# Column sums of W1 as row sums on VectorE, over a second copy of W1

## What was changed

A row-wise copy of W1 for passes 8 and 10 becomes an input of its own (1 MB each, hidden units on the partitions). SyncE loads it behind chunks (4, 2) and (8, 3). VectorE sums its rows in four pieces of 128x512 for each pass. GpSimd's additions and TensorE's products with ones go. Five fillers stand at the first turn, where four alternated with the column sums.

```diff
+COL_PIECES = 4
+COL_AT = [(5, 0), (5, 2), (7, 0), (7, 2), (8, 3), (9, 0), (9, 1), (9, 2)]
+W1T_AFTER = [CHUNKS * 4 + 2, CHUNKS * 8 + 3]
...
             def load_chunk(q):
                 if q >= RAW:
                     wait_low(sp, q - RAW)
-                before, k = divmod(q - RAW, CHUNKS)
-                if before in UNSCALED and k < 2:
-                    sp.wait_ge(w1_added, 2 * UNSCALED.index(before) + k + 1)
...
+            def load_w1_rows(i):
+
+                wait(sp, col_done, COL_PIECES * i)
+                sp.dma_start(W1T[:], w1t[i]).then_inc(w1t_in, 16)
...
+                if q in W1T_AFTER:
+                    load_w1_rows(W1T_AFTER.index(q))
...
-            def add_w1(E):
-
-                wait(pool, col_mm, UNSCALED.index(E))
-                for k in range(2):
-                    q = chunk_no(E, k)
-                    pool.wait_ge(raw_in[q % RAW], 16 * (q // RAW + 1))
-                    src = by_chunk(RAWW[:, q % RAW])
-                    nc.gpsimd.tensor_tensor(W1C[:, 512 * k:512 * (k + 1)], src[:, 0], src[:, 1], ALU.add
-                                            ).then_inc(w1_added, 1)
...
-            add_w1(L2[0])
             pad(C - 1)
...
-            add_w1(L3[0])
             rstd(JOB_L2)
...
+            def column_sum(i, piece):
+
+                dve.wait_ge(w1t_in, 16 * (i + 1))
+                at = slice(HT // COL_PIECES * piece, HT // COL_PIECES * (piece + 1))
+                nc.vector.tensor_reduce(colsum[:, i, at], W1T[:, at], AX.X, ALU.add).then_inc(col_done, 1)
+
             def mean_into_bias(E):

                 i, col = UNSCALED.index(E), column_of(E)
-                dve.wait_ge(col_mm, i + 1)
+                dve.wait_ge(col_done, COL_PIECES * (i + 1))
                 dve.wait_ge(neg_done, job_of(col) + 1)
                 wait(dve, b1s_done, i)
-                nc.vector.tensor_scalar(mean_part[:], COLSUM[:, :, 0], NEG[:, col:col + 1], None, ALU.mult
+                nc.vector.tensor_scalar(mean_part[:], colsum[:, i], NEG[:, col:col + 1], None, ALU.mult
                                         ).then_inc(mean_part_done, 1)
...
                     for weights in splits(E, j, LO_AT):
                         w_lo(*weights)
+                if (E, j) in COL_AT:
+                    column_sum(*divmod(COL_AT.index((E, j)), COL_PIECES))
...
-            def column_sums(E, tiles=range(HT)):
-
-                i = UNSCALED.index(E)
-                pe.wait_ge(w1_added, 2 * (i + 1))
-                wait(pe, b1s_done, i)
-                for t in tiles:
-                    ins = nc.tensor.matmul(COLSUM[:, t], W1C[:, t * PART:(t + 1) * PART], ones2[:], start=t == 0,
-                                           stop=t == HT - 1)
-                if HT - 1 in tiles:
-                    ins.then_inc(col_mm, 1)
...
-                    if E == L3[0] and 3 * j + k < HT // 2:
-                        column_sums(E, range(2 * (3 * j + k), 2 * (3 * j + k) + 2))
...
                 if E in L2:
-                    for t in range(0, HT, 2):
-                        column_sums(E, range(t, t + 2))
+                    for _ in range(5):
                         stay_busy_beside(E)
```

More of the change, by code:

```diff
@@ L111, in halves, with build @@
     return [(slice(HALF * h, HALF * (h + 1)), h if e % 2 == 0 else 1 - h) for h in range(2)]
-def build(nc, x, w, b1, b2, b2own, cw_band, cw_edge, cw_own, cb_own, edge_pairs, out):
+def build(nc, x, w, w1t, b1, b2, b2own, cw_band, cw_edge, cw_own, cb_own, edge_pairs, out):
     with ExitStack() as ctx:
@@ L132, in build @@
         XN = sb("XN", [PART, DC, N])
-        ones2 = sb("ones2", [PART, 2])
         mean_part = sb("mean_part", [PART, HT])
         B1S = sb("B1S", [PART, len(UNSCALED), HT])
-        W1C = sb("W1C", [PART, H])
+        W1T = sb("W1T", [PART, HT, D])
+        colsum = sb("colsum", [PART, len(UNSCALED), HT])
         Xh = sb("Xh", [PART, 2, DC, N], F32R)
@@ L192, in build @@
         WARM = bank("WARM")
-        COLSUM = WARM[:, PART:PART + 2 * HT].rearrange("p (t o) -> p t o", o=2)
         x_in = [sem(f"x_in{i}") for i in range(PAIRS + 1)]
@@ L215, in build @@
         conv_mm, x2_done = sem("conv_mm"), sem("x2_done")
-        w1_added, col_mm, mean_part_done, b1s_done = (sem("w1_added"), sem("col_mm"), sem("mean_part_done"),
+        w1t_in, col_done, mean_part_done, b1s_done = (sem("w1t_in"), sem("col_done"), sem("mean_part_done"),
                                                       sem("b1s_done"))
@@ L357, in _ @@
             nc.gpsimd.memset(half[:], -0.5).then_inc(consts, 1)
-            nc.gpsimd.memset(ones2[:], 1.0).then_inc(consts, 1)
-            pool.wait_ge(consts, 4)
+            pool.wait_ge(consts, 3)
             def rstd(J):
@@ L549, in first_chunk_hi @@
                                      ).then_inc(count, 1)
-            act.wait_ge(consts, 4)
+            act.wait_ge(consts, 3)
             nc.scalar.activation(gelu_table[:], gelu_table[:], ACT.Gelu_apprx_tanh)
@@ L1002, in conv_edges @@
                 ins.then_inc(conv_mm, 1)
-            pe.wait_ge(consts, 4)
+            pe.wait_ge(consts, 3)
             stay_busy(10)
@@ L1068, in weights_of, with rows_of @@
         return np.concatenate([first.reshape(2, PART, WCOLS), second.reshape(2, PART, WCOLS)])
+    def rows_of(w1):
+        return w1.T.reshape(HT, PART, D).transpose(1, 0, 2)
     def inputs_of(core):
@@ L1116, in inputs_of @@
             "w": np.stack([weights_of(of("w1", f, ch), of("w2", f, ch), i % 2) for i, (f, ch) in enumerate(passes)]),
+            "w1t": np.ascontiguousarray(np.stack([rows_of(of("w1", *passes[E])) for E in UNSCALED])),
             "b1": np.ascontiguousarray(np.stack([of("b1", f, ch).reshape(HT, PART).T for f, ch in passes], 1)),
@@ L1131 @@
     out = nc.dram_tensor("out", (2, PART, DC, N), F32, kind="ExternalOutput").ap()
-    build(nc, t["x"], t["w"], t["b1"], t["b2"], t["b2own"], t["cw_band"], t["cw_edge"], t["cw_own"], t["cb_own"],
+    build(nc, t["x"], t["w"], t["w1t"], t["b1"], t["b2"], t["b2own"], t["cw_band"], t["cw_edge"], t["cw_own"], t["cb_own"],
           t["edge_pairs"], out)
```

## The program it belongs to

```python
h = jnp.einsum('bend,edh->benh', x, w1) + b1[None, :, None, :]
h = jax.nn.gelu(h)                      # approximate=False in L3
out = jnp.einsum('benh,ehd->bend', h, w2) + b2[None, :, None, :]
...
x = x + _L0_conv_ref(_gn(x), ...)
x = x + _L1_conv_ref(_gn(x), ...)
x = x + _L2_conv_ref(_gn(x), ...)
x = x + _L3_conv_ref(_gn(x), ...)
```

## Baseline

| | |
|---|---|
| time, median of 3 runs | 181.03 us (180.88 to 196.06) |
| the profiled execution's own time | 179.45 us |
| its span, slowest core | 177.7 us (cores: 175.0 to 177.7) |
| TensorE busy | 171.2 us, 96% |
| VectorE busy | 142.7 us, 80% |
| ScalarE busy | 128.8 us, 72% |
| GpSimd busy | 79.9 us, 45% |
| DMA | 30.09 MB, 169 GB/s |

### One profiled run, no edit

The page is one execution under the profiler, slowest core; times in us unless marked ns, Lnnn a source line. Parts: engine busy times, 40 slices in busy tenths (PEclk is TensorE's granted clock), DMA queues, the critical chain, the costliest instruction groups (busy, mean ns, idle before and its releaser), DMA issues.

```text
span 177.7 us, 3502 instructions; the slowest of 8 cores (175.0 to 177.7 us)
## 1 busy us (share of the span) xinstructions
PE 171.2 (96%) x1308; PEld 166.6 (94%) x1308; DVE 142.7 (80%) x228; ACT 128.8 (72%) x222; POOL 79.9 (45%) x79
## 2 busy tenths in 40 slices
PE   7589999999999999999999999999999999999994
PEld 7489999999999999999999998779999999999993
DVE  0376989969999999899999997786189985689541
ACT  3179969799789889799887894451079979199630
POOL 3079915996059971299430900100069400298000
PEclk9957999999999999999999999996599999999999
DMA  6899999999725995553746554300008660300011
GB/s 140 245 301 368 243 315 333 347 252 346 249 93 130 327 233 212 168 194 118 231 148 206 160 210 121 124 2 0 0 8 238 221 235 13 117 3 4 0 59 59
DMA packets 9793, 30.09 MB, mean 169 GB/s; under 512 B 1632, under 2 KB 2544, under 8 KB 9776
## 3 DMA queue, kind: packets, MB, share of 16 engines
q1 hardware_dynamic: 9776, 29.86, 53.7%
HBM read 29.27 MB, written 0.52 MB: 168 GB/s over the span
## 4 chain that ended last, share of the span: by engine, by line
PE 75%; issue 10%; POOL 8%; DMA 4%; DVE 1%; SPq 0%; ACT 0%; DVEq 0%; POOLq 0%
PE ACC L976 30%; PE G L948 18%; PE CONV L948 15%; PE CONV L991 7%; DMA RAWW<-w 4%; POOL W1C L409 3%; POOL P L440 2%; PE STAT L976 2%; POOL Xl L399 1%; PE ACC L896 1%; PE WARM L917 1%; PE CONV L999 1%; POOL XN L389 1%; POOL RS L364 1%; DVE XN L634 1%
## 5 line engine op out<-in xcount | busy, mean ns | idle before, releaser
L364 POOL TENSOR_TENSOR RS<-VE,half 128x1 f32<-128x1 f32 (+1 forms) x8 | 7.1, 884 | 66.2 <-DVE VE L623 66.2
L679 DVE TENSOR_TENSOR W1l<-RAWW,W1h 128x1024 fp32r<-128x1024 f32 x23 | 33.3, 1450 | 1.9 <-ACT W1h L462 1.4
L679 DVE TENSOR_TENSOR W2l<-RAWW,W2h 128x1024 fp32r<-128x1024 f32 x23 | 29.2, 1270 | 2.0 <-ACT W2h L462 1.9
L976 PE MATMUL ACC<-Hl,W2h 128*128 128x256 f32 x184 | 30.3, 283 | 0.0
L976 PE MATMUL ACC<-Hh,W2h 128*128 128x256 f32 x184 | 30.1, 282 | 0.0
L976 PE MATMUL ACC<-Hh,W2l 128*128 128x256 f32 x184 | 30.0, 282 | 0.0
L462 ACT ACTIVATE W2h<-RAWW 128x1024 fp32r<-128x1024 f32 x23 | 24.1, 1056 | 2.5 <-DMA RAWW<-w 2.5
L976 PEld LDWEIGHTS ACC<-Hl,W2h 128*128 128x128 f32 x184 | 25.4, 188 | 0.3 <-DVE Hl L683 0.2
L976 PEld LDWEIGHTS ACC<-Hh,W2l 128*128 128x128 f32 x184 | 25.4, 188 | 0.0
L976 PEld LDWEIGHTS ACC<-Hh,W2h 128*128 128x128 f32 x184 | 25.4, 188 | 0.0
L462 ACT ACTIVATE W1h<-RAWW 128x1024 fp32r<-128x1024 f32 x23 | 24.1, 1057 | 0.3 <-DMA RAWW<-w 0.2
(11 more groups left out here) (99 smaller groups left out, 327.3 us busy)
## 6 DMA issues: line engine op xcount, KB each, us to landing
RAWW<-w SPq DMA_DIRECT2D x47, 512.0 KB, 4.9
XT<-x SPq DMA_DIRECT2D x3, 512.0 KB, 10.8
P<-cw_band SPq DMA_DIRECT2D x3, 512.0 KB, 10.0
XT<-x SPq DMA_DIRECT2D x2, 256.0 KB, 3.3
RAWW<-w SPq DMA_DIRECT2D x2, 256.0 KB, 6.5
XT<-cw_edge SPq DMA_DIRECT2D x1, 288.0 KB, 4.0
out<-XT SPq DMA_DIRECT2D x1, 256.0 KB, 2.0
out<-XT SPq DMA_DIRECT2D x2, 128.0 KB, 1.7
```

The source lines that it names most:

```text
L364: nc.gpsimd.tensor_tensor(RS[:, s], VE[:, s], half[:, s], ALU.pow).then_inc(rs_done, 1)
L679: nc.vector.tensor_tensor(dst, src, high.bitcast(F32), ALU.subtract).then_inc(wlo, 1)
L976: ins = nc.tensor.matmul(product_of(E, m), w[:, par, TPU * j + i, m * PART:(m + 1) * PART], high[:, u % RING, N * i:N * (i + 1)], start=j ...
```

## On the chip

Run time went up by 3.4%.

The changed kernel is slower: 187.23 us (186.04 to 189.5, 6 runs) against 180.95 us before, a ratio of 1.0338 with a 95% interval of 1.0299 to 1.0377, some 6.1 us. The profiled execution took 186.35 us; its longest span is 184.6 us on core 5.

A forecast was written before the change was run, and what follows sets the result against it. TensorE was taken to set the time, with VectorE also busy 9.88 of 10 us. The terms -1.0 - 0.4 + 0.3 gave -1.1 us, so 179.9 us from 181.03, range 178.0 to 181.8.

The forecast's parts named there:

- the turn into pass 8: First unscaled pass: column sums go, products start 2.1 us earlier but at about half clock, so worth about 1.0 us.
- the turn into pass 10: Second unscaled pass: 1.8 us of TensorE column sums go, but VectorE's deviation waits behind W2's split; gain 0.4 us.
- the row sums: Eight added sums of 128x512 on VectorE, 0.6 us each, four in the full first eight passes; charged 0.3 us.
- The 2 MB more of loads find the queues half idle: Load queues: the added 2 MB meet a share of 0.61; no time was charged in the sum.
- Hidden, as TensorE runs units ahead: First eight passes: most of the four row sums' 2.4 us on VectorE was expected not to reach TensorE.
- GpSimd's additions relieve VectorE: First eight passes: removing GpSimd's additions was to relieve VectorE, supporting the charge of only 0.3 us; no separate size.
- The way to the other side that was named: VectorE's 2.4 us of sums reach TensorE whole, against the 1.4 us gain: 182.0 us; no chance of its own given.

## Afterwards

### Why the prediction was wrong

Forecast was 179.9 us (178.0 to 181.8), a gain of 1.1: 1.0 us won at the turn into pass 8, 0.4 us at the turn into pass 10, 0.3 us lost to the row sums. Measured was a loss of 6.1. The step that failed is the sentence on the loads, "The 2 MB more of loads find the queues half idle": it read the loads as bytes against a mean share of 0.61 and put them at nothing, and left out that the second load has a wait, in one queue with the chunks that come after it.

**The main cause, with its number.** The second 1 MB load of W1 goes into the one buffer of the copy, so it waits for the fourth row sum, which ends at 107.3 us. SyncE issues in order, so no load leaves between 98.7 and 107.3 us. Then the megabyte goes first, the weight chunks of pass 9 and the edge rows of the convolution behind it; the DMA engines are full (share 0.99), and the first chunk is usable at 117.7 us, 10.0 us after its issue. ScalarE, which takes the chunks ahead of the convolution's scaled rows, has stood idle 8.56 us, TensorE stands up to 3.9 us at the convolution, and behind that its clock falls to 0.50. With a second buffer, so that the load waits for nothing, the kernel took 178.69 us, 0.9953 of the kernel before. With the wait kept and the load left out it took 178.17 us, and with the load moved behind the chunks of pass 9 178.72 us. Each takes away the whole loss; the changed kernel itself took 1.034 and, on another chip, 1.036 of the kernel before. With ScalarE's splits of these chunks moved behind its steps for the convolution it still took 186.51 us: the scaled rows were then in time, but the edge rows, from the same jammed queue, were not. The three that take the loss away ran on a chip of their own, beside the kernel before but not beside the changed one.

**Why 6 us, when the wait is 3.9.** In the repeated execution of the changed kernel, cores 3 and 5 (the longest and the shortest, 184.5 and 174.7 us) start the convolution at 108.51 and 107.11 us, and pass 8 at 131.42 and 123.05 us: core 3 loses 6.97 us in this stretch alone. Its wait is 3.6 us of that. The other 3.4 us, found by subtraction, go with the clock: 1.00 on core 5 throughout, 0.79, 0.50 and 0.50 on core 3 in the three stretches of 4 us from 120 to 132 us, where the last six band products take 2.93 us on core 3 and 1.66 on core 5, and ten filler products 2.50 and 1.38. These 7 us are counted against a core at full clock; the slowest core of the kernel before also had only 0.79 over 116 to 132 us, so how much of the 6.1 us is new low clock stays open. The time is that of the slowest of eight cores, so a wait that is over 2.5 us on half of them is paid whole.

That the idle time brings the low clock is not shown. For it speak the order in time and the cores of this execution: waits of 2.6 to 3.7 us go with a clock of 0.69 to 0.89 over 116 to 132 us, waits of 1.3 us and less with 1.00. Against a simple rule speak two other executions. In the kernel before, the clock over the same stretch was 0.79 to 0.89 on four cores that had no such wait. And with ScalarE's order changed, a core that waited 2.5 us kept 1.00, while one that waited 1.8 us had 0.68. No run changed the clock alone.

**One queue, in order.** Behind the waiting load no other left the queue for 8.6 us. The trace agrees here with the Trainium skill, "DMA: Bandwidth & Descriptors", section "Anatomy of one DMA — SWDGE (gpsimd) path" (the loads there are GpSimd's, here they are SyncE's), which says: "any semaphore wait happens on the issuing sequencer before dispatch". The edge rows, a few KB, were usable only at 121.2 us when ScalarE's order was changed, though issued by 113.95 us, with megabytes ahead of them; with a second buffer nobody waited for them. That fits what the Trainium skill says in the section "Queues, rings and completion order" of the same page: each DMA engine takes the descriptors of a queue in order.

**Turn into pass 8: the number came out by luck, and it was too small.** Forecast: products 2.1 us earlier, but at half clock, so 1.0 us. From the end of the last edge products to the first product of pass 8, core 5 took 120.46 to 123.09 us before and 122.76 to 124.36 us with a second buffer: 2.63 and 1.60 us, a gain of 1.03. But the clock was full in both over this piece. The gain is three of the eight pieces, column sums and fillers, that stood between them, at 0.33 us each. The low clock, which the forecast took as given, lies behind the first product, and it is gone. Core 5, four products of pass 8 before, then with a second buffer:

```profile
123.99 1.05 PE L948 MATMUL G<-Xh,W1l 128*128 128x256 f32 x4
```

```profile
124.91 0.64 PE L939 MATMUL G<-Xh,W1l 128*128 128x256 f32 x4
```

Up to the first product with W2, the turn took 9.1 us before on the four cores whose clock held, 10.6 us on three and 11.98 us on core 6, the slowest; with a second buffer it took 7.9 to 8.0 us on all eight. It gives 1.1 us where the clock had held, and 2.6 to 4.0 us where it had not.

**Turn into pass 10: right up to the variance, wrong behind it.** Forecast 0.4 us, since VectorE's split of W2 stands ahead of the deviation. From the first product of pass 10 to the variance product it took 4.47 us before and 4.16 with a second buffer: 0.31 us, while 1.8 us of column sums went. TensorE waits twice, 0.57 us each, for VectorE. Right behind these waits the clock falls to half on some cores. Core 5, the same four products before, then with a second buffer:

```profile
154.11 0.64 PE L948 MATMUL CONV<-Xh,W1l 128*128 128x256 f32 x4
```

```profile
153.93 1.05 PE L939 MATMUL CONV<-Xh,W1l 128*128 128x256 f32 x4
```

Up to the first product with W2, all eight cores took 8.1 us before. With a second buffer five took 7.8 us and three 9.3 us, and these three are its slowest (177.1, 176.3 and 176.1 us). So the turn gives 0.3 us where the clock holds and costs 1.2 us where it falls. It fell here on 28 of 56 cores in the profiled executions of the changed kernel and its variants, and on none of eight in the kernel before, whose column sums stood between the groups. That their absence lets the clock fall is argued from this count; no run put fillers in their place.

**Row sums on VectorE, right in duration, the charge too small.** Forecast 0.6 us each, measured 0.68, beside 0.68 to 0.69 for the low part of 128x512. This agrees with the Trainium skill, "VectorE: DVE Perf Modes", whose perf-mode tier table puts this reduction and the fp32 tensor_tensor at the same 1x rate. Charged were 0.3 us. Without the first four sums TensorE's busy time over 80 to 110 us rose from 28.78 to 29.91, 1.1 us, and the kernel's time fell by 0.5 us (medians) to 1.1 us (ratios, whose intervals overlap). "Hidden, as TensorE runs units ahead" didn't hold on an engine that had 0.12 us idle in 10. That GpSimd's additions relieve VectorE did hold: one split of 1,024 elements that ran beside them at 100.9 us took 2.05 us before, and over 95 to 117 us of the changed kernel none takes more than 1.23. That is 0.8 us, against 2.0 us of sums in the same stretch.

**The way to the other side that was named.** It was this term, at 2.4 us. It was the wrong one to fear: it cost less than half of that, and the term that decided had no price at all.

With the queue mended the kernel is 0.5% faster than before (0.2 to 0.7%), near the forecast of 0.6%, but by errors that offset one another: more won at the turn into pass 8, less or nothing won at the turn into pass 10, more lost to the sums. How they add up in the slowest core was not worked out, as that is not the same core in both kernels.

### What to carry to other kernels

A load that waits for a reader is a barrier for all loads behind it in its queue. Ask of each added load not only what share its bytes take, but when its wait ends, what stands behind it, and how much slack those have: here 5.0 us of slack took delays of up to 5.0 us for nothing, and one of about 9 us cost 6. A load into a reused buffer belongs behind the loads that are needed sooner, or into a buffer of its own. If several readers hang on one late queue, moving one of them shows nothing, as the next one takes its place. And where small products between waits are taken out, look at TensorE's clock behind them, not only at the time that they took.

### What the runs showed of the hardware that was not expected

Half clock shows up without a long wait: behind two waits of 0.57 us at the turn into pass 10 (four products in 1.05 us in place of 0.64), and in the kernel before without any wait at the turn into pass 8. On which cores it shows changes from execution to execution.

A 1 MB load took 7.5 to 10.9 us to land with all eight cores loading, and the chunks behind it up to 10.7 us, where 3.6 us was the median over the same part of the kernel before. Identical cores with the same queue differ widely: in one execution of the changed kernel ScalarE's waits for the chunks of pass 9 were 5.2 us on core 5 and 8.9 us on core 3, and the first stayed inside the slack while the second did not. Which cores are hit changes from run to run; what decides it stays open.
